# The norm ahead of a depthwise convolution as four GpSimd operations per row, its staging as a copy

## The chip, the cores and the metric

The kernel runs on the eight cores of one Trainium2 chip. The same program runs on every core; no core talks to another. The time of a run is that of the slowest core, in microseconds on the device.

## What is computed

The input is 32 frames of 56 x 56 positions with 96 channels. Four videos of 8 frames each take two cores apiece; a core finishes 4 frames (`OWN = 4`). Two layers follow each other. In each, a token mixer with a residual is followed by a feed-forward network with a residual, and each part is preceded by a norm over the channels without learned scale:

```python
def _ln_c(v, eps=1e-6):
    m = jnp.mean(v, axis=-1, keepdims=True)
    s = jnp.var(v, axis=-1, keepdims=True)
    return (v - m) / jnp.sqrt(s + eps)

x = x + _L0_conv_ref(_ln_c(x), ...)            # focal modulation in space and in time
t = t + _L0_ffn_ref(_ln_t(t), ...)             # 96 -> 384 -> 96, fp8 products, relu
x = x + _L1_conv_ref(_ln_c(x), kernel, alpha, bias)
t = t + _L1_ffn_ref(_ln_t(t), ...)
```

`_L1_conv_ref` is a depthwise 5 x 5 convolution of its normalised input; the result c gives the gate alpha * c + bias, and the mixer returns gate * x + x of the same normalised input. The change is in the norm that makes this input.

## The kernel before

A core works through five stages; a comment-free program with one instruction list for each engine and semaphores between them.

- A: load the frames row by row (R = 28 rows of 2 x 56 = 112 positions), norm, and project to the spatial and temporal contexts.
- B: the depthwise convolutions of layer 0, two channels at a time.
- C, the fused stage: for each row the output projection and residual of layer 0's mixer, layer 0's whole feed-forward network, and the norm ahead of layer 1's convolution.
- G: layer 1's convolution and gate, four channels (a quad) at a time, 24 quads.
- The last stage: layer 1's feed-forward network and the store.

In stage C a Python loop `turns(R, 0, 9, turn)` writes each engine's list: in turn k an engine does one step of several rows, the later steps for earlier rows. The order within a turn is written out by hand. GpSimd's turn is: scale row k-2 into `f_x` (fp8, L314 by way of `norm_scale`); the norm for the convolution of row k-8 (`scale_d`, L1261); add the feed-forward result of row k-6 to the residual stream (`res`, L1259); centre row k-1 into `f_xn` (L310). VectorE's turn (L1126) is: product, the two reciprocals (L306), bias and relu of the hidden layer (L1083, three operations on fp16), bias add (`yb`, L1107, fp16), statistics for the convolution's norm (`bn_d`, L292), the mixer's residual (L1124), statistics for the feed-forward's norm, on odd rows the hidden layer's cast to fp8 (L1092; ScalarE does the even rows), and the product with q (L1114). TensorE's turn (L684) holds among others the transposes of `f_x` (L625) and the products that L1114 waits for (L666).

The norm needs the mean and 1/sd of each of the 112 positions and 4 frames of a row; they lie in `stats` and `st_rstd`, a column for each frame. `scale_d` makes two things: `d_mr`, the mean times 1/sd (L1265, 112 x 4), and `xn1`, the row times 1/sd (L314, 112 x 384, the 1/sd broadcast along the channels). The mean is not yet subtracted in `xn1`, which overlies the tile `second` and is named so in the profile.

In stage G GpSimd stages a quad: it reads 4 channels of all 112 slabs (28 rows x 4 frames) out of `xn1`, so with a stride of 96 elements, subtracts `d_mr`, and writes `g_x` (L1289, 112 x 448). Between the stagings it zeroes the edge columns of the next quad's band weights (`cut_gw`, L325) after their DMA has landed; five band buffers are in flight, and SP loads the next when TensorE is through with the buffer. So GpSimd's list is cut 0, stage 0, cut 1, stage 1 and so on. TensorE's `conv` (L572) waits for both, ScalarE makes the gate, and VectorE multiplies with `g_x` (L1145) and adds to the residual (L1151). GpSimd's list enters stage G when the last norm is done (`after_C`).

Of the kernel before, what the change touches and what calls it, by code (L numbers as in the profile page):

```python
# [18 lines left out]
ALU = mybir.AluOpType  # L19
ACT = mybir.ActivationFunctionType  # L20
AX = mybir.AxisListType
F32 = mybir.dt.float32
# [6 lines left out]
OWN = 4  # L29
W = 56  # L30
R = W // 2
POS = 2 * W
SLABS = R * OWN
# [12 lines left out]
NS = SLABS  # L46
# [15 lines left out]
BANDS = 3  # L62
# [4 lines left out]
def metaformer(nc, x, strips, frame_taps, weights, ffn_weights_in, constants, out):  # L67
# [5 lines left out]
    def place(name, shape, dt):  # L73
        size = {F32: 4, F16: 2, FP8: 1}[dt]
        for d in shape[1:]:
            size *= d
        t = nc.alloc_sbuf_tensor_at(name, shape, dt, offset=cursor[0])
        cursor[0] += size + (-size) % 32
        return t
# [27 lines left out]
    sgate = place("sgate", [POS, 2, NS], F32)  # L107
    sums = place("sums", [POS, C, OWN], F32)
    g3_cols = place("g3_cols", [C, OWN, CG + 1], F32)
    d_mr = place("d_mr", [POS, SLABS], F32)  # L110
    phase_base = cursor[0]


# [63 lines left out]
    with ExitStack() as ctx:  # L177
# [39 lines left out]
        nA, nD = Norm("a"), Norm("d")  # L217
# [94 lines left out]
        def norm_scale(pool, s, n, src, dst, count=OWN, **cast):  # L312
            pool.wait_ge(s.rstd, n + 1)
            nc.gpsimd.tensor_tensor(dst, src, wide(st_rstd[:, s.slot + n % s.depth, 0:count], count), ALU.mult, **cast).then_inc(s.normed, 1)  # L314
# [855 lines left out]
        def _(pool):  # L1170
# [87 lines left out]
                pool.wait_ge(sF[l].yb, n + 1)  # L1258
                nc.gpsimd.tensor_tensor(x_row(n), x_row(n), f_y[:, n % DEPTH], ALU.add).then_inc(sF[l].out, 1)  # L1259

            def scale_d(n):  # L1261

                i = nD.slot + n % 2
                pool.wait_ge(nD.rstd, n + 1)
                nc.gpsimd.tensor_tensor(d_mr[:, OWN * n:OWN * n + OWN], moment(i, 1, OWN), st_rstd[:, i, 0:OWN], ALU.mult).then_inc(nD.centred, 1)  # L1265
                pool.wait_ge(c_trt, n + 1)
                pool.wait_ge(nD.centred, n + 1)
                norm_scale(pool, nD, n, x_row(n), xn1[:, OWN * n:OWN * n + OWN, :])

            def turn(k, c):  # L1270
                f = layer(0, c)
                c(scale_f, k - 2)
                c(scale_d, k - 8)
                f(res, k - 6)
                c(centre_f, k - 1)
            turns(R, 0, 9, turn)
# [8 lines left out]
            for i in range(QUADS):  # L1285

                if i - BANDS + 1 > 0:
                    pool.wait_ge(g_mul, i - BANDS + 1)
                nc.gpsimd.tensor_tensor(g_x[:, i % BANDS], xn1[:, :, 4 * i:4 * i + 4].rearrange("p s g -> p g s"),  # L1289
                                        d_mr[:].unsqueeze(1).to_broadcast([POS, 4, NS]), ALU.subtract).then_inc(g_x_in, 1)  # L1290
                cut_gw(i + 1)
            after_G(pool)

# [75 lines left out]
```

## Time and profile before

| what | us |
|---|---|
| time of the runs, median (lowest to highest of 3) | 669.96 (668.18 to 675.74) |
| the profiled execution's own time | 666.65 |
| its span, slowest core (cores 650.6 to 664.7) | 664.7 |
| busy: TensorE, VectorE, ScalarE, GpSimd | 599.4, 542.3, 443.6, 392.5 |
| L314 into `xn1` (`second`): 28 operations | 25.5, mean 0.911 |
| L1265 (`d_mr`): 28 operations | 6.1, mean 0.218 |
| L1289 (`g_x`): 24 operations | 32.8, mean 1.368 |

The span runs from the first to the last instruction of the slowest core, core 1 here; the run's time has a little more around it. The profile calls the engines PE (TensorE; PEld its weight loads), DVE (VectorE), ACT (ScalarE), POOL (GpSimd) and SP. L1265 is line 1265 of the kernel; where a helper issues the instruction the line is the helper's, so that L314 stands for three norms, told apart by the tile that they write. A row of a timeline has the start (us from the span's start), the duration, the engine, the line, the operation, output <- inputs, output and input shapes, the count, and in brackets how long the engine had been idle and whose result ended that.

### The profile page before, as it was taken

The page shows a single profiled execution, that of the slowest core. Times are in us where ns is not written, and L with a number is a line of the kernel's source. Part 1 is how long each engine was busy: PE and PEld are TensorE (multiplying, and loading weights), DVE is VectorE, ACT ScalarE, POOL GpSimd, SP SyncE. Part 2 cuts the span into 40 slices and gives each one's busy share as a digit, 9 for nine tenths or more (in the row PEclk, how much of TensorE's full clock was granted, in tenths as well). Part 3 has the DMA queues.
Part 4 walks back from the last instruction along what each step waited for, and adds up shares of the span by engine and source line. Part 5 has one row for each costly group of instructions (what it writes and reads, how often), then busy time and mean ns, then how long its engine had stood idle before and what let it go on. Part 6 is the DMA issues. An engine that isn't in the chain of part 4 may idle for free. (4 is left out here: it accounts for less than half of the span.)

```text
span 664.7 us, 14830 instructions; the slowest of 8 cores (650.6 to 664.7 us)
## 1 busy us (share of the span) xinstructions
PE 599.4 (90%) x5028; PEld 506.1 (76%) x5028; DVE 542.3 (82%) x1468; ACT 443.6 (67%) x850; POOL 392.5 (59%) x455
## 2 busy tenths in 40 slices
PE   5999999999999999999989999999968997668763
PEld 5988888888888888888868877777658997334442
DVE  4754567459999999999987999999973656999996
ACT  3653456577777777777736888888752222699895
POOL 5331234146888888888733688888887664022335
PEclk9985799999999999999999999999959999585676
DMA  6464654714665454445016622222105994012223
GB/s 180 144 182 117 183 191 138 236 48 124 187 163 148 123 128 125 124 126 129 24 42 161 180 74 73 67 72 74 33 2 138 230 236 95 1 41 54 53 53 93
DMA packets 36967, 76.33 MB, mean 115 GB/s; under 512 B 16314, under 2 KB 24954, under 8 KB 36766
## 3 DMA queue, kind: packets, MB, share of 16 engines
q1 hardware_dynamic: 36718, 69.76, 39.6%
q10 hardware_dynamic: 176, 5.64, 2.3%
q8 instruction: 41, 0.67, 0.4%
q14 instruction: 32, 0.26, 0.1%
HBM read 65.75 MB, written 15.28 MB: 122 GB/s over the span
## 5 line engine op out<-in xcount | busy, mean ns | idle before, releaser
L1259 POOL TENSOR_TENSOR spat<-spat,f_y 112x384 f32<-112x384 f32 x56 | 54.0, 965 | 76.4 <-DVE f_y L1107 76.4
L314 POOL TENSOR_TENSOR a_x<-a_x,st_rstd 112x768 f32<-112x768 f32 x28 | 41.1, 1469 | 81.3 <-DVE st_rstd L306 81.3
L642 PEld LDWEIGHTS ps<-w2q,f_h 128*128 128x128 fp8e5 x672 | 41.5, 114 | 53.4 <-issue 30.4
L642 PE MATMUL ps<-w2q,f_h 128*128 128x96 fp8e5 x672 | 48.1, 235 | 25.3 <-ACT f_y L881 21.2
L1207 POOL TENSOR_TENSOR p1t<-g1t,tgate 64x392 f32<-64x392 f32 x48 | 48.7, 1015 | 32.4 <-DVE acct L1034 21.9
L572 PE MATMUL ps<-g1s,b_w 112*112 112x108 f32 (+1 forms) x576 | 65.7, 264 | 0.7 <-DVE spat L1023 0.7
L572 PEld LDWEIGHTS ps<-g1s,b_w 112*112 112x112 f32 x576 | 61.6, 178 | 5.8 <-issue 5.8
L518 PEld LDWEIGHTS ps<-w_all,a_xB 97*128 97x128 f32 x392 | 52.8, 208 | 15.7 <-issue 15.7
L572 PE MATMUL ps<-g_x,g_w 112*112 112x108 f32 (+1 forms) x576 | 59.3, 263 | 3.1 <-POOL g_x L1289 2.0
L867 ACT ACTIVATE f_h<-ps 128x1344 f16<-128x1344 f32 x47 | 60.6, 1289 | 1.3 <-PE ps L633 0.6
L572 PEld LDWEIGHTS ps<-g_x,g_w 112*112 112x112 f32 x576 | 57.7, 178 | 4.8 <-issue 4.3
L301 ACT ACTIVATE st_rstd<-stats,cols 112x4 f32<-112x4 f32 (+1 forms) x112 | 31.0, 296 | 39.3 <-DVE stats L292 38.9
L633 PE MATMUL ps<-f_xT,w1q 96*128 96x448 fp8e5 x168 | 52.1, 428 | 3.4 <-ACT f_h L867 2.5
L518 PE MATMUL ps<-w_all,a_xB 97*128 97x99 f32 x392 | 52.5, 290 | 1.8 <-DVE second L961 1.8
L292 DVE BATCH_NORM_STATS2 stats<-spat 112x6 f32<-112x192 f32 x168 | 51.5, 348 | 1.8 <-POOL spat L1259 0.8
L1083 DVE TENSOR_SCALAR f_h<-f_h,b1q 128x448 f16<-128x448 f16 x141 | 52.1, 423 | 1.0 <-ACT f_h L867 0.9
L1040 DVE TENSOR_TENSOR second<-acct,ps 64x196 f32<-64x196 f32 x96 | 49.5, 516 | 0.7
L914 ACT ACTIVATE ps<-ps,cols,gate_in 112x448 f32<-112x448 f32 x24 | 16.7, 697 | 47.9 <-PE ps L572 47.9
L1217 POOL TENSOR_TENSOR p2t<-g2t,tgate 64x392 f32<-64x392 f32 x48 | 48.7, 1014 | 0.0
L961 DVE COPY second<-ps 128x396 f32<-128x396 f32 (+1 forms) x56 | 28.3, 515 | 21.2 <-PE ps L518 19.4
L794 ACT ACTIVATE b_tx<-second 128x392 f32<-128x392 f32 x48 | 44.6, 929 | 0.0
L1197 POOL TENSOR_TENSOR b_su<-b_su,cols 56x232 f32<-56x232 f32 x48 | 39.1, 816 | 5.5 <-ACT b_su L789 5.5
(122 smaller groups left out, 1692.3 us busy)
## 6 DMA issues: line engine op xcount, KB each, us to landing
b_w<-strip_copies SPq DMA_DIRECT2D x24, 593.2 KB, 5.6
g_w<-strip_copies SPq DMA_DIRECT2D x24, 593.2 KB, 7.8
b_w<-strip_copies SPq DMA_DIRECT2D x24, 397.2 KB, 5.3
a_x<-in_x SPq DMA_DIRECT2D x28, 336.0 KB, 3.7
q_scratch<-a_q SPq DMA_DIRECT2D x28, 168.0 KB, 2.8
c_q<-q_scratch SPq DMA_DIRECT2D x28, 168.0 KB, 2.3
c_x<-in_x SPq DMA_DIRECT2D x28, 168.0 KB, 2.3
y<-spat SPq DMA_DIRECT2D x28, 168.0 KB, 2.8
```

The costliest lines, as they stand in the source:

```text
L292: op = nc.vector.bn_stats(stats[:, s.slot + n % s.depth, i, :], src[:, 2 * i:2 * i + 2, :].rearrange("p t c -> p c t"))
L518: mm = nc.tensor.matmul(ps[:, A_T[h], CG * (b - lo):CG * (b - lo) + CG], a_xB[:, n % 2, TP * b:TP * b + TP], wft[:, :], start=True, stop=True)
L572: mm = nc.tensor.matmul(o[:, lo:hi], w[:, POS * (1 - off):POS * (2 - off)], rhs[:, lo + off * OWN:hi + off * OWN], start=(i == 0), stop=(i ...
L633: mm = nc.tensor.matmul(ps[:, f_bank(l, n) + m, 0:HALF], w1q[l][:, 128 * m:128 * m + 128], f_xT[:, n % DEPTH, :], start=True, stop=True)
L642: mm = nc.tensor.matmul(ps[:, F_Y, C * j:C * j + C], f_h8[:, n % 2, HALF * m + POS * j:HALF * m + POS * j + 128], w2q[l][:, m, :], start=( ...
L794: nc.scalar.activation(b_tx[:, p % 2], t_block_cols(p, TP), ACT.Copy).then_inc(b_tx_in, 1)
L867: nc.scalar.activation(h16_slot(l, n), ps[:, f_bank(l, n):f_bank(l, n) + HB, 0:HALF], ACT.Copy).then_inc(sF[l].h16, 1)
L1040: op = nc.vector.tensor_tensor(temp[0:OWNP, :, 2 * p + g], acct[0:OWNP, p % 2, g], ps[OWNP * g:OWNP * g + OWNP, B_TM[p % 2], 0:NT], ALU.add)
L1083: op = nc.vector.tensor_scalar(h16_slot(l, n)[:, m, :], h16_slot(l, n)[:, m, :], b1q[l][:, m:m + 1], 0.0, ALU.add, ALU.max)
L1207: nc.gpsimd.tensor_tensor(p1t[0:OWNP, p % 2], g1t[0:OWNP, p % 2], both(tgate[0:OWNP, 0]), ALU.mult).then_inc(b_p1t, 1)
L1217: nc.gpsimd.tensor_tensor(p2t[0:OWNP, p % 2], g2t[0:OWNP, p % 2], both(tgate[0:OWNP, 1]), ALU.mult).then_inc(b_p2t, 1)
L1259: nc.gpsimd.tensor_tensor(x_row(n), x_row(n), f_y[:, n % DEPTH], ALU.add).then_inc(sF[l].out, 1)
```

## The change

`scale_d` becomes `norm_d`. `d_mr` and its tile go, and with them one GpSimd operation per row and the wait between it and the scaling. The scaling of a row is no longer one operation over 112 x 384 with a broadcast operand but four over 112 x 96, one per frame, each of which subtracts the frame's mean and multiplies by its 1/sd, both given as one scalar per partition. The wait for the transposed temporal tile (`c_trt`) now stands ahead of all of it, as the tile `xn1` lies over the temporal data. `xn1` then holds the finished norm, and the staging of a quad is a plain copy with the same access patterns. Nothing on the other engines is edited.

```diff
--- before.py
+++ after.py
@@ -107,7 +107,6 @@
     sgate = place("sgate", [POS, 2, NS], F32)
     sums = place("sums", [POS, C, OWN], F32)
     g3_cols = place("g3_cols", [C, OWN, CG + 1], F32)
-    d_mr = place("d_mr", [POS, SLABS], F32)
     phase_base = cursor[0]
 
 
@@ -1258,19 +1257,20 @@
                 pool.wait_ge(sF[l].yb, n + 1)
                 nc.gpsimd.tensor_tensor(x_row(n), x_row(n), f_y[:, n % DEPTH], ALU.add).then_inc(sF[l].out, 1)
 
-            def scale_d(n):
+            def norm_d(n):
 
                 i = nD.slot + n % 2
                 pool.wait_ge(nD.rstd, n + 1)
-                nc.gpsimd.tensor_tensor(d_mr[:, OWN * n:OWN * n + OWN], moment(i, 1, OWN), st_rstd[:, i, 0:OWN], ALU.mult).then_inc(nD.centred, 1)
                 pool.wait_ge(c_trt, n + 1)
-                pool.wait_ge(nD.centred, n + 1)
-                norm_scale(pool, nD, n, x_row(n), xn1[:, OWN * n:OWN * n + OWN, :])
+                for j in range(OWN):
+                    op = nc.gpsimd.tensor_scalar(xn1[:, OWN * n + j, :], x_row(n)[:, j, :], moment(i, 1, OWN)[:, j:j + 1], st_rstd[:, i, j:j + 1],
+                                                 ALU.subtract, ALU.mult)
+                op.then_inc(nD.normed, 1)
 
             def turn(k, c):
                 f = layer(0, c)
                 c(scale_f, k - 2)
-                c(scale_d, k - 8)
+                c(norm_d, k - 8)
                 f(res, k - 6)
                 c(centre_f, k - 1)
             turns(R, 0, 9, turn)
@@ -1286,8 +1286,7 @@
 
                 if i - BANDS + 1 > 0:
                     pool.wait_ge(g_mul, i - BANDS + 1)
-                nc.gpsimd.tensor_tensor(g_x[:, i % BANDS], xn1[:, :, 4 * i:4 * i + 4].rearrange("p s g -> p g s"),
-                                        d_mr[:].unsqueeze(1).to_broadcast([POS, 4, NS]), ALU.subtract).then_inc(g_x_in, 1)
+                nc.gpsimd.tensor_copy(g_x[:, i % BANDS], xn1[:, :, 4 * i:4 * i + 4].rearrange("p s g -> p g s")).then_inc(g_x_in, 1)
                 cut_gw(i + 1)
             after_G(pool)
 
```

## Rows read from the trace of the kernel before

**Rows 1.** The head of the page: span of the slowest core.

```profile
span 664.7 us, 14830 instructions; the slowest of 8 cores (650.6 to 664.7 us)
```

**Rows 2.** Busy time of each engine (instructions) in two stretches, core 1; then clock, DMA.

```profile
380.00:480.00 100.00, 96.06 (x959) 77.18 (x958) 93.13 (x274) 86.01 (x150) 83.87 (x101) 1.00 0.23 66
489.90:499.60 9.70, 8.38 (x64) 8.01 (x64) 6.29 (x19) 2.05 (x7) 8.79 (x13) 0.65 0.01 3
```

**Rows 3.** GpSimd's timeline of one pair of turns: start, duration, operation, [idle before <-releaser].

```profile
409.23 1.56 POOL L314 TENSOR_TENSOR f_x<-f_xn,st_rstd 112x384 fp8e5<-112x384 f32 x1 [0.83 <-DVE st_rstd L306]
410.75 0.19 POOL L1265 TENSOR_TENSOR d_mr<-stats,st_rstd 112x4 f32<-112x4 f32 x1
411.08 0.82 POOL L314 TENSOR_TENSOR second<-spat,st_rstd 112x384 f32<-112x384 f32 x1
411.86 0.89 POOL L1259 TENSOR_TENSOR spat<-spat,f_y 112x384 f32<-112x384 f32 x1
...
413.76 0.83 POOL L314 TENSOR_TENSOR f_x<-f_xn,st_rstd 112x384 fp8e5<-112x384 f32 x1 [0.23 <-DVE st_rstd L306]
414.55 0.23 POOL L1265 TENSOR_TENSOR d_mr<-stats,st_rstd 112x4 f32<-112x4 f32 x1
414.91 1.01 POOL L314 TENSOR_TENSOR second<-spat,st_rstd 112x384 f32<-112x384 f32 x1
415.88 0.88 POOL L1259 TENSOR_TENSOR spat<-spat,f_y 112x384 f32<-112x384 f32 x1
417.02 1.30 POOL L310 TENSOR_TENSOR f_xn<-spat,stats 112x384 f32<-112x384 f32 x1 [0.26 <-DVE stats L292]
...
419.15 1.56 POOL L314 TENSOR_TENSOR f_x<-f_xn,st_rstd 112x384 fp8e5<-112x384 f32 x1 [0.82 <-DVE st_rstd L306]
```

**Rows 4.** VectorE's and TensorE's timeline of the same pair, the instructions that the argument names.

```profile
409.04 0.80 DVE L1083 TENSOR_SCALAR f_h<-f_h,b1q 128x448 f16<-128x448 f16 x3
...
410.94 0.36 PE L625 MATMUL ps<-ident,f_x 112*128 112x112 fp8e5 x4 [0.30 <-POOL f_x L314]
...
412.13 0.62 DVE L1114 TENSOR_TENSOR c_prod<-ps,c_q 96x448 f32<-96x448 f32 x1 [0.38 <-PE ps L666]
...
413.59 1.38 DVE L1083 TENSOR_SCALAR f_h<-f_h,b1q 128x448 f16<-128x448 f16 x3
...
414.89 0.35 DVE L1107 TENSOR_TENSOR f_y<-f_y,b2q 112x384 f16<-112x384 f16 x1
...
415.55 0.36 PE L625 MATMUL ps<-ident,f_x 112*128 112x112 fp8e5 x4
```

**Rows 5.** TensorE's timeline of the second convolution, core 1.

```profile
501.53 34.23 PE L572 MATMUL ps<-g_x,g_w 112*112 112x112 f32 x336 [2.00 <-POOL g_x L1289]
536.43 15.32 PE L572 MATMUL ps<-g_x,g_w 112*112 112x112 f32 x144 [0.68 <-issue]
552.10 9.87 PE L572 MATMUL ps<-g_x,g_w 112*112 112x112 f32 x96 [0.34 <-issue]
```

**Rows 6.** Line 1265's instructions: nanoseconds at least, median and most; first and last start.

```profile
L1265 POOL TENSOR_TENSOR d_mr<-stats,st_rstd x28: 191/214/316, 381.0 to 498.4; 112x4 f32<-112x4 f32 x28
```

**Rows 7.** Groups by line of GpSimd: count, busy us, mean ns, idle before.

```profile
L325 POOL TENSOR_TENSOR b_w<-b_w,consts 112x48 f32<-112x48 f32 x24 | 21.9, 911 | 0.1
...
L1178 POOL MEMSET a_xT<- 1x448 f32 x2 | 0.9, 466 | 0.1
```

**Rows 8.** GpSimd's timeline where the fused stage ends and the convolution starts.

```profile
498.38 0.20 POOL L1265 TENSOR_TENSOR d_mr<-stats,st_rstd 112x4 f32<-112x4 f32 x1 [0.16 <-DVE st_rstd L306]
498.71 0.82 POOL L314 TENSOR_TENSOR second<-spat,st_rstd 112x384 f32<-112x384 f32 x1
...
500.04 1.34 POOL L1289 TENSOR_TENSOR g_x<-second,d_mr 112x448 f32<-112x448 f32 x1
```

**Rows 9.** GpSimd's timeline in the middle of the second convolution.

```profile
534.69 0.32 POOL L325 TENSOR_TENSOR g_w<-g_w,consts 112x80 f32<-112x80 f32 x1 [1.61 <-DMA g_w<-strip_copies]
```

**Rows 10.** TensorE's timeline of the second convolution, core 0.

```profile
493.16 57.31 PE L572 MATMUL ps<-g_x,g_w 112*112 112x112 f32 x576 [1.61 <-POOL g_x L1289]
```

## The prediction

> **What bounds the kernel now.** I read the page's head first, then the busy time by stage, then the timeline of the stage that the change touches. The slowest core spans 664.7 us [rows 1]; its profiled execution took 666.65 us, so 1.95 us lie around the span, and it stands 3.3 us under the median of the runs shown (669.96). The sum below is made against 666.65 and then carried over to the median.
>
> The change touches two stages. The first, the fused stage of projection and first feed-forward layer, runs its full turns from about 380 to 483 us. There TensorE is busy 96.06 of 100 us, VectorE 93.13 and GpSimd 83.87 [rows 2]: no engine has much room, so the order of waits decides. The timeline of one pair of turns [rows 3] shows it. A pair lasts 9.92 us (scaling into f_x at 409.23 and again at 419.15); the two turns differ because the fp8 cast of the hidden layer alternates between ScalarE and VectorE. GpSimd waits three times in a pair: 0.83 and 0.23 us ahead of f_x, both for VectorE's reciprocal, and 0.26 us ahead of f_xn, for VectorE's statistics: 1.32 us in all. Around it [rows 4] TensorE waits 0.30 us for GpSimd's f_x in the first turn, VectorE then waits 0.38 us for TensorE, and from 412.13 to the next pair VectorE runs without a wait. So the chain is VectorE through the second turn, its reciprocal, f_x on GpSimd, the transpose on TensorE, and back. The norm that is changed is not a link of it; it is in the same queue behind f_x and ahead of the residual add and f_xn.
>
> The second stage is the convolution, from 500 us. TensorE starts when the first staged quad is there, and [rows 5] shows that it then has one stop of 0.68 and one of 0.34 us.
>
> **The norm, per row.** Removed: the small product d_mr, a wait for its own semaphore, and the scaling of 384 columns. From the start of d_mr to the start of the residual add this took 411.86 - 410.75 = 1.11 us in the first turn and 415.88 - 414.55 = 1.33 us in the second, where the scaling took 1.01 instead of 0.82 us beside VectorE's bias add [rows 3, 4]. Added: four operations of 96 columns with two per-partition scalars each. No such form ran on GpSimd, so I bound it. From below: a whole GpSimd operation of 4 columns takes 0.19 us at best [rows 6], and 96 columns at the rate of a pure write (0.466 us for 448 [rows 7], so at most 1.04 ns each) add 0.10, less the 0.04 us by which consecutive operations overlap in [rows 3] (411.08 + 0.82 = 411.90 against a next start of 411.86): 0.25 us. From above, the dearest short operation in the trace: 48 columns in 0.911 us [rows 7], a cut in the stage before. I take the rate of the scaling itself, (0.82 - 0.19) / 380 = 1.66 ns a column: 0.19 + 96 x 1.66 ns - 0.04 = 0.31 us, because that operation is the nearest in kind and in place. Four are 1.24 us: +0.13 us in the first turn; in the second, with the same 0.19 us lost beside the bias add, 1.43 against 1.33, +0.10.
>
> Where does that go? In the first turn into the 0.23 us that GpSimd waits ahead of the second f_x; in the second turn into 0.26 + 0.83. Both hide it, so the pair stays 9.92 us: 0. With less than 0.31 us each nothing is gained either, since f_x starts by VectorE's reciprocal. If the first turn's cover is used up, the second f_x is late; TensorE took it at 415.55 though it was done at 414.59 [rows 3, 4], so another 0.9 us passes before TensorE is late. No wait is added: the wait for the transposed temporal tile now stands ahead of all of the norm, but it is for a transpose eight turns back and long done; behind it in the queue stand the residual add and f_xn. The wait for d_mr's semaphore goes. No DMA is touched, and SP's queue is not. The 448 bytes per partition of d_mr move later tiles; no row ties a duration to that: 0, whichever way.
>
> **The tail of the stage.** From 489.9 to 499.6 us GpSimd is busy 8.79 of 9.70 us [rows 2]: the last rows' norms and residual adds follow each other there, and the last norm ends the stage. It starts 0.16 us after GpSimd came free [rows 8]. So about four norms lie on the path; each was 1.15 to 1.23 us there (498.38 + 0.33 + 0.82 for the last) and becomes 1.24: 4 x 0.01 to 0.09, **+0.2 us**. By the bounds (1.00 and 3.64 us for four) it is -0.6 to +10.
>
> **The staging copy.** Before, a subtraction of 448 columns with one strided input: 1.34 us [rows 8]. Per column that is (1.34 - 0.19) / 444 = 2.59 ns against 1.66 for the packed scaling, so the stride costs 0.93 ns. A copy drops one of two reads; taking half of 1.66 for one read it is 448 x (0.83 + 0.93) ns + 0.19 = 0.98 us, 0.36 less. Bounds: 0.47 (the pure write [rows 7]) and 1.34 or slightly more. One such saving comes at the stage's start, where TensorE waits for the first quad: **-0.36 us**.
>
> Later quads seem free, since GpSimd needs 1.37 + 0.32 us of a quad's 2.5. They are not quite. Each staging stands behind the cut of the same quad's weights, and that cut waits for a DMA (1.61 us at 534.69 [rows 9]); TensorE stopped 0.68 us and went on at 536.43 [rows 5], right after the staging that began behind that cut. So on this core the path is weights landing, cut, staging, matmul, and five bands are in flight: one trip round serves five quads. Core 0 ran its 576 matmul passes in 57.31 us without a stop [rows 10]; this core took 501.53 to 561.97, 60.44 us [rows 5]. Of these 3.1 us a staging 0.36 us shorter can give back at most 24 / 5 x 0.36 = 1.7; as the DMAs may only wait longer, I take half: **-0.9 us**. By the bounds 0 to -3.1.
>
> **Sum:** 0 + 0.2 - 0.36 - 0.9 = -1.1 us, 665.6 on the profile's footing and 669.96 - 1.1 = **668.9 us** beside the median.
>
> **Rivals.**
> *Port turns, slower by less than 1%.* In [rows 4] the three bias-and-relu operations take 0.80 us in the first turn and 1.38 in the second, and f_x is the mirror image, 1.56 and 0.83 [rows 3]: whichever came first made the other wait for a whole operation. Four short operations make four new occasions in the second turn, from 414.55, beside the last relu and the bias add, on VectorE's unbroken stretch. One or two of them ahead of VectorE cost 0.3 to 0.5 us a pair over eleven pairs (turns 8 to 29): +3 to +5.5, so 672 to 675. The Trainium skill, SBUF — State Buffer, section Who interferes with whom, says that VectorE in a two-port mode or with two SBUF inputs and a reading GpSimd operation hold a port pair as an exclusive lock for a whole instruction, first come first served; [rows 3, 4] agree. Against it: d_mr starts at the same place today, and the relu behind it is not visibly held.
> *Re-phasing, faster.* If the norm exceeds its 0.23 us cover, the second f_x comes behind the relus; VectorE's second turn loses 0.58 us (1.38 - 0.80), but f_x costs GpSimd 0.73 more. Its pair is then 9.92 - 1.32 + 0.73 + 2 x 0.25 = 9.83: some -1 us, 668. Only if GpSimd were short as well could both turns last 4.6 us (the scaling of f_x at 409.23 to the next at 413.76 is 4.5): 0.7 x 11 = -7.7, with the convolution's part 661.
> *GpSimd becomes the bound, slower.* The place is the four operations; a norm that is longer than today by more than 0.66 us (half of 1.32), 4 x 0.47 us, makes every pair longer. With D the excess over 1.22 us: 22 x (D - 0.66) + 4 x D - 1.3. It passes +6.7 us at D = 0.87, 0.52 us an operation; at 0.60 us (D = 1.18) +14.8, 685; at 0.911 us (D = 2.42) +47, 717. For it: the fetch of the scalars is unpriced here, and a third of today's cheap 0.19 us for each of two columns would already make 0.44. Against: the 4-column operation, with its two reads and a write to set up, is cheap. The Trainium skill, GPSIMD Engine Reference, section Performance pitfalls for Q7 kernels, charges about 102 cycles for each small read command; by that, an estimate, two scalars would put an operation near 0.48 us and the time near 672. No row here shows it.
> *It doesn't do what it says.* The copy, still strided, costs what the subtraction did: the convolution's 1.3 us stay away, 670.3.
>
> **Numbers.** Forecast 0.46; port turns 0.17; re-phasing 0.12, of which 0.04 at its far end; GpSimd the bound, past its 0.52 us, 0.18; copy no cheaper 0.07. A measurement of this kernel can tell about 1% from no change. Within 1%: 0.46 + 0.17 + 0.08 + 0.07, less 0.02 for port turns at more than two operations: 0.76. Slower 0.20, faster 0.04. Range: from 664, the forecast with the cheapest copy and norm and part of the re-phasing, to 680, the GpSimd bound at some 0.56 us; outside lie 0.13 above and 0.04 below, and the rest of 2 in 10 is run to run spread.
>
> **What would show it.** After: four operations a row on GpSimd near 0.35 us each, f_x still starting on the reciprocal, the pair still 9.92 us; the copy near 1 us, TensorE's first convolution 0.3 us sooner after the last norm, and its convolution stretch below 60.4 us. Wrong if the waits ahead of f_x vanish from the table of waits (GpSimd the bound), if the relu group's mean changes (ports), or if an operation takes 0.5 us and more.

## The result, and the profile after

The changed kernel takes 703.05 us (median of 6 runs, 700.09 to 717.81) where the kernel before takes 670.46 beside it (6 runs): the ratio is 1.0476, with a 95% interval of 1.0430 to 1.0521. The prediction said 668.9 us and no change. The profiled execution took 701.44 us, with a span of 699.3. Ratios leave runs out in which a die was slowed down; where few were left, the interval is wide, and the length of the fused stage within a core is compared instead.

That length is the steadiest measure here. From the first scaling into `f_x` to the first cut of the convolution's weights a core took 145.9 to 146.7 us before and 174.7 to 175.0 us after, on all eight cores. The other terms, as means over the eight cores: the stage starts at 348.7 us before and 348.6 after, the convolution's matmuls take 58.6 and 60.4 us, what follows them 103.2 and 103.0. The mean span grew by 29.3 us (658.8 to 688.1), so **the fused stage with its 28.1 us is nearly the whole loss**.

Groups by line of the kernel after, core 3, whose lines are one lower than before from the removed tile on (busy us, mean ns of one, idle before and whose result ended it):

```profile
L1266 POOL TENSOR_SCALAR second<-spat,stats,st_rstd 112x96 f32<-112x96 f32 x112 | 88.4, 799 | 0.0
L1082 DVE TENSOR_SCALAR f_h<-f_h,b1q 128x448 f16<-128x448 f16 x141 | 73.9, 577 | 1.2 <-ACT f_h L866 1.1
...
L313 POOL TENSOR_TENSOR f_x<-f_xn,st_rstd 112x384 fp8e5<-112x384 f32 x28 | 24.6, 877 | 8.0 <-DVE st_rstd L305 6.3
L1289 POOL COPY g_x<-second 112x448 f32<-112x448 f32 x24 | 23.2, 968 | 4.9 <-DVE ps L1144 4.9
```

The norm was 25.5 + 6.1 us of GpSimd's time and is 88.4: four operations of 0.80 us where the prediction had 0.31. GpSimd's idle time ahead of `f_x`, 17.0 us before, is 8.0, most of it before the stage has filled up. The copy is 0.97 us. VectorE's relu went from 0.423 to 0.577 us though nothing of it was edited. In the profile's chain of work that ended last, the norm heads the list of lines:

```profile
POOL second L1266 11%; PE ps L571 9%; PE ps L517 5%; DMA a_x<-in_x 5%; DVE spat L1022 4%; DVE second L1039 4%; DVE acct L1033 4%; DVE f_x L1100 3%; POOL f_x L313 3%; DVE stats L291 3%; PE ps L492 3%; PE ps L508 3%; DVE p1s L1012 3%; POOL f_xn L309 3%; POOL spat L1258 3%
```

A pair of turns on GpSimd after the change, core 0 (start, duration, operation), which answers to [rows 3]:

```profile
395.10 0.83 POOL L313 TENSOR_TENSOR f_x<-f_xn,st_rstd 112x384 fp8e5<-112x384 f32 x1
395.91 2.90 POOL L1266 TENSOR_SCALAR second<-spat,stats,st_rstd 112x96 f32<-112x96 f32 x4
398.78 0.88 POOL L1258 TENSOR_TENSOR spat<-spat,f_y 112x384 f32<-112x384 f32 x1
399.62 0.86 POOL L309 TENSOR_TENSOR f_xn<-spat,stats 112x384 f32<-112x384 f32 x1
400.56 0.82 POOL L313 TENSOR_TENSOR f_x<-f_xn,st_rstd 112x384 fp8e5<-112x384 f32 x1
401.37 3.60 POOL L1266 TENSOR_SCALAR second<-spat,stats,st_rstd 112x96 f32<-112x96 f32 x4
404.94 0.88 POOL L1258 TENSOR_TENSOR spat<-spat,f_y 112x384 f32<-112x384 f32 x1
```

No row has a bracket: GpSimd waits for nobody any more. Its queue sums up to the pair, which lasts 11.62 us instead of 9.92. The others wait for it. TensorE's and VectorE's timeline of the same core in the second turn:

```profile
401.53 0.36 PE L624 MATMUL ps<-ident,f_x 112*128 112x112 fp8e5 x4 [0.24 <-POOL f_x L313]
```

```profile
399.29 2.23 DVE L1082 TENSOR_SCALAR f_h<-f_h,b1q 128x448 f16<-128x448 f16 x3
...
403.35 0.84 DVE L1091 CAST f_h<-f_h 128x1344 fp8e5<-128x1344 f16 x1
```

TensorE waits for `f_x` in both turns now (0.59 and 0.24 us). The three relus, 0.80 and 1.38 us in [rows 4], take 2.17 and 2.23: all of GpSimd's `f_xn` and `f_x` now fall beside them. And the second block is 0.7 us longer than the first, as one of its four operations stands beside VectorE's cast (the dearest single one took 1.49 us, the median 0.68).

At the end of the stage the last norms stand one behind the other, core 0:

```profile
521.36 0.88 POOL L1258 TENSOR_TENSOR spat<-spat,f_y 112x384 f32<-112x384 f32 x1
522.23 2.68 POOL L1266 TENSOR_SCALAR second<-spat,stats,st_rstd 112x96 f32<-112x96 f32 x4
524.89 0.87 POOL L1258 TENSOR_TENSOR spat<-spat,f_y 112x384 f32<-112x384 f32 x1
525.75 5.35 POOL L1266 TENSOR_SCALAR second<-spat,stats,st_rstd 112x96 f32<-112x96 f32 x8
531.34 0.32 POOL L324 TENSOR_TENSOR g_w<-g_w,consts 112x80 f32<-112x80 f32 x1 [0.23 <-POOL second L1266]
```

From the last `f_x` to that cut it is 26.1 us, before 16.7. So the 28.1 us are, but for rounding, 11 pairs x 1.70 = 18.7 and a tail of 9.5.

### The profile page after: what moved, and what is told of

Read it like the earlier page. It is cut to its first block, busy times and chain, and to the rows that moved or that the text cites. A ratio compares the mean times of both kernels' runs of the same rounds, so it can differ in the third digit from the quotient of the medians.

```text
span 699.3 us, 14886 instructions; the slowest of 8 cores (681.5 to 699.3 us)
## 1 busy us (share of the span) xinstructions
PE 612.5 (88%) x5028; PEld 513.0 (73%) x5028; DVE 561.7 (80%) x1468; ACT 444.1 (64%) x850; POOL 428.3 (61%) x511
## 4 chain that ended last, share of the span: by engine, by line
DVE 35%; PE 27%; POOL 19%; issue 12%; DMA 5%; ACT 2%; POOLq 0%; SPq 0%; DVEq 0%; ACTq 0%
POOL second L1266 11%; PE ps L571 9%; PE ps L517 5%; DMA a_x<-in_x 5%; DVE spat L1022 4%; DVE second L1039 4%; DVE acct L1033 4%; DVE f_x L1100 3%; POOL f_x L313 3%; DVE stats L291 3%; PE ps L492 3%; PE ps L508 3%; DVE p1s L1012 3%; POOL f_xn L309 3%; POOL spat L1258 3%
## 5 line engine op out<-in xcount | busy, mean ns | idle before, releaser
L1266 POOL TENSOR_SCALAR second<-spat,stats,st_rstd 112x96 f32<-112x96 f32 x112 | 88.4, 799 | 0.0
L641 PEld LDWEIGHTS ps<-w2q,f_h 128*128 128x128 fp8e5 x672 | 43.0, 116 | 53.3 <-issue 30.2
L1082 DVE TENSOR_SCALAR f_h<-f_h,b1q 128x448 f16<-128x448 f16 x141 | 73.9, 577 | 1.2 <-ACT f_h L866 1.1
L641 PE MATMUL ps<-w2q,f_h 128*128 128x96 fp8e5 x672 | 49.7, 240 | 24.0 <-ACT f_y L880 18.6
L571 PEld LDWEIGHTS ps<-g_x,g_w 112*112 112x112 f32 x576 | 58.6, 182 | 10.9 <-issue 10.9
L632 PE MATMUL ps<-f_xT,w1q 96*128 96x448 fp8e5 x168 | 54.2, 442 | 2.8 <-ACT f_h L866 1.9
L913 ACT ACTIVATE ps<-ps,cols,gate_in 112x448 f32<-112x448 f32 x24 | 16.7, 697 | 49.5 <-PE ps L571 49.5
L291 DVE BATCH_NORM_STATS2 stats<-a_x 112x6 f32<-112x192 f32 x112 | 32.1, 349 | 18.3 <-DMA a_x<-in_x 18.1
```

Of the source, the lines that this page charges most:

```text
L291: op = nc.vector.bn_stats(stats[:, s.slot + n % s.depth, i, :], src[:, 2 * i:2 * i + 2, :].rearrange("p t c -> p c t"))
L571: mm = nc.tensor.matmul(o[:, lo:hi], w[:, POS * (1 - off):POS * (2 - off)], rhs[:, lo + off * OWN:hi + off * OWN], start=(i == 0), stop=(i ...
L632: mm = nc.tensor.matmul(ps[:, f_bank(l, n) + m, 0:HALF], w1q[l][:, 128 * m:128 * m + 128], f_xT[:, n % DEPTH, :], start=True, stop=True)
L641: mm = nc.tensor.matmul(ps[:, F_Y, C * j:C * j + C], f_h8[:, n % 2, HALF * m + POS * j:HALF * m + POS * j + 128], w2q[l][:, m, :], start=( ...
L1082: op = nc.vector.tensor_scalar(h16_slot(l, n)[:, m, :], h16_slot(l, n)[:, m, :], b1q[l][:, m:m + 1], 0.0, ALU.add, ALU.max)
L1266: op = nc.gpsimd.tensor_scalar(xn1[:, OWN * n + j, :], x_row(n)[:, j, :], moment(i, 1, OWN)[:, j:j + 1], st_rstd[:, i, j:j + 1], ALU.subtr ...
```

## The experiments

"Pair" is the mean period of two turns in the steady part, "stage" the length defined above. The kernel before has 9.92 and 146.6 us, the kernel after 11.62 and 174.75.

### Which half of the change: norm_only and copy_only

```diff
 norm_only, against after: the copy is a subtraction again, of zeros
+            nc.gpsimd.memset(d_mr[:], 0.0).then_inc(nD.centred, 1)
...
-                nc.gpsimd.tensor_copy(g_x[:, i % BANDS], xn1[:, :, 4 * i:4 * i + 4]...)
+                nc.gpsimd.tensor_tensor(g_x[:, i % BANDS], xn1[:, :, 4 * i:4 * i + 4]..., d_mr[:]..., ALU.subtract)
 copy_only, against before: the staging is the copy, the norm stays
```

> The changed kernel with the staging put back to a subtraction (of zeros, set once), so that the norm alone is changed. If the whole loss lies in the four operations of the norm: as long as the changed kernel, 1.045 to 1.055 of the kernel before (700 to 707 us). If the copy gave back what the prediction booked for it (0.36 us at the start and up to 1.7 behind late weights), 1 to 2 us longer than the changed kernel; if the weights' DMAs eat it, within 0.5 us of it.

> The kernel before with the staging as a copy and nothing else; the subtraction of the mean is left out of the computation. The copy takes 0.97 us instead of 1.37. Theory of the prediction: 0.36 us sooner at the first quad and some 0.9 us behind late weights: 0.998 of the kernel before (669 us). Rival, the weights' DMAs take back all of it: 1.000 (670.5 us), the first convolution 0.4 us sooner after the last norm, the convolution's stretch as long as before.

norm_only has the whole loss: pair 11.62, stage 174.75 us (the run gave no ratio). copy_only has none: 0.9997 [0.9947, 1.0047], stage 146.5. Its copy is short, and TensorE's first product of the convolution starts 1.34 us behind the first cut instead of 1.77, on all eight cores. Most of what the later copies save turns into waits of the cut for its weights (core 1):

```profile
L1289 POOL COPY g_x<-second 112x448 f32<-112x448 f32 x24 | 23.3, 971 | 3.5 <-DVE ps L1145 3.4
...
L325 POOL TENSOR_TENSOR g_w<-g_w,consts 112x80 f32<-112x80 f32 x24 | 7.7, 320 | 21.7 <-DMA g_w<-strip_copies 21.4 <-POOL second L314 0.2
```

On this core the cut waited 17.9 us for DMAs before and waits 21.4 here; as a mean over the cores its idle time grew from 14.7 to 21.3 us, 6.6 of the 9.5 us that 24 shorter copies free. The convolution took 57.8 us against 58.6 as a mean over the cores; relu_first and relu_first_no_wait below, with the convolution of the kernel before, have 58.8 and 58.3, so a gain of up to 0.8 us is possible and not shown.

### What one operation costs: bench, bench_steps and bench_pairs

Idle GpSimd operations stand behind the kernel's last work, where no other engine disturbs them.

```diff
+            for _ in range(4):
+                nc.gpsimd.tensor_scalar(dst(96), src(96), mean, scale, ALU.subtract, ALU.mult)
+            for _ in range(2):
+                nc.gpsimd.tensor_scalar(dst(384), src(384), 0.5, 2.0, ALU.subtract, ALU.mult)
...
```

> The kernel before, with a row of GpSimd operations on idle tiles added after its last residual add, when VectorE has nothing left to do; the outputs are unchanged and only the durations of the added operations count. They are: subtract-and-multiply with two per-partition scalars on 96, 48 and 384 columns, the same with two constants on 96 and 384, a multiplication by one per-partition scalar on 96, a product with a broadcast operand on 96 and 384, a copy of 96 and of 384. The question is what makes one operation of the new norm cost 0.68 us instead of the 0.31 us predicted. Fetching two per-partition scalars: 96, 48 and 384 columns with scalars cost 0.68, about 0.60 and about 1.1 us, and with constants 96 columns cost about 0.35. Two arithmetic steps on each column, (0.68 - 0.19) / 96 = 5.1 ns: 48 columns 0.44, 384 columns 2.15 us, constants no cheaper, one scalar and one step near 0.4. A dear start of this operation whatever its operands: 48 columns 0.6, constants 0.68. The product on 96 columns should take 0.35 us in all three.

> The kernel before with further idle GpSimd operations behind its last residual add, only their durations count: on 96 and on 384 columns, a multiplication by one per-partition scalar, by a constant; subtract a constant and multiply by a scalar; add and multiply constants; multiply and add with two scalars. Subtract-and-multiply with two scalars grew by 3.34 ns a column, twice the product's 1.67. If each arithmetic step costs a pass of 1.67 ns: one step 1.67 ns a column, 0.21 + 0.16 = 0.37 us on 96 columns with a constant. If the form itself costs 3.34 ns a column: one step costs what two do, 0.53 us. If each fetched scalar costs 0.075 us: one scalar and one constant 0.61 us on 96 columns, two scalars 0.68, whatever the operations.

> The kernel before with idle GpSimd operations behind its last residual add, only their durations count, 96 and 384 columns each: add and multiply with two scalars; multiply and subtract with two; subtract and multiply with two (0.68 and 1.65 us before); add and add with two; multiply and add with constants (add and multiply with constants had 0.28 and 0.52, multiply and add with two scalars 0.43 and 0.67, subtract and multiply with constants 0.53 and 1.51). If a subtraction anywhere makes the operation slow, 3.34 ns a column: rows 2 and 3 slow, the others 0.84 ns a column. If only some named pairs are fast (multiply with add, add with multiply): row 4 slow as well. If the scalars are what is slow in add and multiply: row 1 at 0.68.

Groups of bench (L1307 and L1311 are the change's form at 96 and 384 columns; L1313 and L1323 the same with constants; L1317 the product of which the prediction took its rate):

```profile
L1311 POOL TENSOR_SCALAR second<-f_xn,stats,st_rstd 112x384 f32<-112x384 f32 x4 | 6.5, 1646 | 0.0
L1323 POOL TENSOR_SCALAR second<-f_xn 112x384 f32<-112x384 f32 x2 | 3.0, 1507 | 0.0
L1307 POOL TENSOR_SCALAR second<-f_xn,stats,st_rstd 112x96 f32<-112x96 f32 x4 | 2.7, 684 | 0.0
L1313 POOL TENSOR_SCALAR second<-f_xn 112x96 f32<-112x96 f32 x4 | 2.0, 535 | 0.0
...
L1325 POOL TENSOR_TENSOR second<-f_xn,st_rstd 112x384 f32<-112x384 f32 x2 | 1.6, 832 | 0.0
L1317 POOL TENSOR_TENSOR second<-f_xn,st_rstd 112x96 f32<-112x96 f32 x4 | 1.3, 350 | 0.0
```

Alone, the change's operation takes 0.68 us. The slope between 96 and 384 columns is (1646 - 684) / 288 = 3.34 ns a column; the product's is (832 - 350) / 288 = 1.67. Two scalars instead of constants add 684 - 535 = 0.15 us an operation, whatever its width (1646 - 1507 = 0.14). Groups of bench_pairs (two scalars each: L1308 add and multiply, L1310 multiply and subtract, L1312 subtract and multiply, L1314 add and add):

```profile
L1310 POOL TENSOR_SCALAR second<-f_xn,st_rstd,stats 112x384 f32<-112x384 f32 x2 | 3.3, 1651 | 0.0
L1312 POOL TENSOR_SCALAR second<-f_xn,stats,st_rstd 112x384 f32<-112x384 f32 x2 | 3.3, 1650 | 0.0
L1314 POOL TENSOR_SCALAR second<-f_xn,stats,st_rstd 112x384 f32<-112x384 f32 x2 | 3.3, 1650 | 0.0
...
L1308 POOL TENSOR_SCALAR second<-f_xn,stats,st_rstd 112x384 f32<-112x384 f32 x2 | 1.3, 660 | 0.0
...
L1308 POOL TENSOR_SCALAR second<-f_xn,stats,st_rstd 112x96 f32<-112x96 f32 x2 | 0.8, 420 | 0.0
```

**Of the forms tried, the price hangs on the pair of operators.** Add and multiply runs at (660 - 420) / 288 = 0.83 ns a column; each of the other three pairs runs at 3.3. In bench_steps multiply and add is as cheap (428 and 668 ns), and a single multiplication by a scalar costs 526 and 1248 ns, 2.5 ns a column: less arithmetic, three times the slope. The Trainium skill, GPSIMD Engine Reference, section Performance pitfalls for Q7 kernels, puts a dependent chain of fp32 operations at 4 cycles an element. At the 1.2 GHz that the same page uses in its section Elementwise — side-by-side cycle accounting, an estimate, that is 3.33 ns; the slope of subtract and multiply agrees. No run shows that a chain is the reason: add and multiply joins two steps as well, at 0.83.

### Operator, scalars or number of operations, in place: constants, one_wide, four_tt and add_mean

```diff
 constants, against after
-  nc.gpsimd.tensor_scalar(xn1[...], x_row(n)[:, j, :], moment(i, 1, OWN)[:, j:j + 1], st_rstd[:, i, j:j + 1], ALU.subtract, ALU.mult)
+  nc.gpsimd.tensor_scalar(xn1[...], x_row(n)[:, j, :], 0.5, 2.0, ALU.subtract, ALU.mult)
 one_wide, against after: one operation for the four frames
+  nc.gpsimd.tensor_scalar(xn1[...], x_row(n), moment(i, 1, OWN)[:, 0:1], st_rstd[:, i, 0:1], ALU.subtract, ALU.mult)
 four_tt, against before: the scaling as four products, d_mr stays
+  nc.gpsimd.tensor_tensor(xn1[...], x_row(n)[:, j, :], st_rstd[:, i, j:j + 1].to_broadcast([POS, C]), ALU.mult)
 add_mean, against after
-  ..., ALU.subtract, ALU.mult)
+  ..., ALU.add, ALU.mult)
```

> The changed kernel with two constants in place of the mean and 1/sd, so that the norm is not normalised; four operations as in the changed kernel, without the fetch of two scalars. By themselves they take 0.51 us instead of 0.67. Theory: the fetch is 0.15 of the 0.37 us by which the prediction missed; the block is some 2.1 to 2.6 us, the excess 0.9 to 1.2, GpSimd still short of idle time: a pair of 10.5 to 10.9 us, 1.015 to 1.03. Rival, that the loss hangs on the scalars (a read of stats and st_rstd that VectorE and ScalarE write): at most 1.01.

> The changed kernel with the norm as one subtract-and-multiply of 384 columns by the first frame's scalars; the scalars of the other three frames are left out. Measured by itself such an operation takes 1.63 us, so the block is 1.63 us instead of 1.11 (first turn), an excess of 0.5 us like that of the four products (0.44) but with one operation instead of four. Theory that a longer block displaces the operations behind it into VectorE's: a pair of turns near 10.5 us as with the four products, 1.006 to 1.014. Rival, that the number of operations costs: pair back at 9.92 us, 0.998 to 1.003.

> The kernel before with its scaling of 384 columns cut into four products of 96 columns, one per frame; the small product and the staging stay. It has the same number of operations at the same place as the changed norm, but of the cheap kind. Theory that GpSimd's queue is the bound by its total time: four of 0.31 us, 1.6 us for the block instead of 1.22, an excess of 0.35 us that the waits ahead of the f_x scalings hide: 1.000 to 1.004 (670 to 673 us), GpSimd still waiting for VectorE's reciprocal. Rival, four occasions to hold the ports against VectorE are what costs: relus longer than 0.42 us in the mean and 1.01 or more (677 us and up).

> The changed kernel with one word changed, the mean added instead of subtracted, so the norm is not the norm. Measured by themselves a multiplication and an addition with two scalars take 0.43 us on 96 columns where subtract and multiply take 0.68. Theory: the pair of operators is what the prediction's step lacked; the block falls to about 1.65 us, like the one wide operation's, and the fused stage from 174.75 to 154 to 157 us: 1.008 to 1.02. Rival, that four operations with scalars cost 0.7 us in this place whatever they compute: 174.75 us and 1.045.

| kernel | a row's norm on GpSimd, us | pair | stage | ratio [interval] |
|---|---|---|---|---|
| before | 1.11, 1.33 | 9.92 | 146.6 | 1 |
| four_tt | 1.55, 1.76 | 10.48 | 154.4 | 1.0116 [1.0023, 1.0209] |
| one_wide | 1.64, 1.76 | 10.61 | 155.9 | 1.0202 [1.0057, 1.0347] |
| add_mean | 1.62, 1.83 | 10.60 | 156.7 | 1.0132 [0.9993, 1.0272] |
| constants | 2.08, 2.08, 2.64, 2.14 | 10.52 | 157.6 | 1.0261 [1.0191, 1.0331] |
| after | 2.90, 3.60 | 11.62 | 174.75 | 1.0476 [1.0430, 1.0521] |

add_mean differs from after in one operator, with the same scalars, operands and count, and its operation falls from 0.80 to 0.46 us on average in place:

```profile
L1266 POOL TENSOR_SCALAR second<-spat,stats,st_rstd 112x96 f32<-112x96 f32 x112 | 50.1, 459 | 0.0
```

18.1 of the 28.1 us go with it. The number of operations is not the cause: one_wide issues one and loses as much as four_tt and add_mean with four. (A norm's time runs to the next operation in the first two rows and to its own end in the others, which adds some 0.03 us; constants repeats after four turns.)

### Only GpSimd's time: idle_work

```diff
 against before, ahead of the scaling
+                for e in range(2):
+                    nc.gpsimd.tensor_tensor(spare[:, u:u + 336], six, st_rstd[:, i, 0:1].to_broadcast([POS, 336]), ALU.mult)
```

> The kernel before with two more products of 336 columns per row on GpSimd, written to an idle tile, ahead of the scaling; nothing reads them. They add 1.42 us to the block. Theory that it is only GpSimd's time that counts: the pair is at least 5.18 (the other GpSimd work of a pair in the changed kernel) + 2.53 + 2.75 = 10.46 us, plus collisions: 10.5 to 11.0, and 4 x 1.42 us in the tail: 1.016 to 1.027. Rival, that the subtract-and-multiply form or its number costs beyond its time: at most 1.01.

The kernel before with 1.42 us of products a row on a tile that nobody reads: 1.0457 [1.0326, 1.0588], pair 11.61, stage 173.05. From `d_mr` to the residual add its norm takes 2.97 us as a mean of four turns, against 3.22 in the kernel after and 1.22 before. So the loss doesn't need the new operation; it needs only that GpSimd is busy for about as long.

### The forecast's own price: four_products

four_tt shows a loss with GpSimd still waiting 0.83 us in each pair. Was there any free cover? Here the norm costs what the prediction said; it leaves out the subtraction of the mean.

```diff
 against after
-  nc.gpsimd.tensor_scalar(xn1[...], x_row(n)[:, j, :], moment(i, 1, OWN)[:, j:j + 1], st_rstd[:, i, j:j + 1], ALU.subtract, ALU.mult)
+  nc.gpsimd.tensor_tensor(xn1[...], x_row(n)[:, j, :], st_rstd[:, i, j:j + 1].to_broadcast([POS, C]), ALU.mult)
```

> The changed kernel with each of a row's four operations a product with 1/sd over 96 columns, in the form measured at 0.35 us; the subtraction of the mean is left out. In four_tt four such products stood for 1.25 us in the first turn and 1.43 in the second, which with no product of the means and no wait ahead of them is the block that the prediction forecast (1.24 and 1.43). So this is the forecast's own norm, at the forecast's own price. The prediction's cover (the waits of GpSimd hide +0.13 and +0.10 us): a pair of 9.92 us, a fused stage of 146.6 to 147, a ratio of 1. The theory that GpSimd's displaced operations hold up VectorE from the first tenths on: four_tt, 0.44 us longer a turn, gave 0.55 us a pair; by that share 0.1 to 0.2 us a pair here, 10.0 to 10.1, stage 148 to 149, unless a threshold lies between. The rival by which the number of separate operations, not their sum, disturbs VectorE: a pair near 10.4 as in four_tt, stage 153 to 154. Tail as before, 16.5 to 17 us.

Core 1, GpSimd and then VectorE, a pair:

```profile
412.22 1.56 POOL L313 TENSOR_TENSOR f_x<-f_xn,st_rstd 112x384 fp8e5<-112x384 f32 x1 [0.82 <-DVE st_rstd L305]
413.75 1.25 POOL L1266 TENSOR_TENSOR second<-spat,st_rstd 112x96 f32<-112x96 f32 x4
414.96 0.88 POOL L1258 TENSOR_TENSOR spat<-spat,f_y 112x384 f32<-112x384 f32 x1
415.80 0.82 POOL L309 TENSOR_TENSOR f_xn<-spat,stats 112x384 f32<-112x384 f32 x1
416.76 0.83 POOL L313 TENSOR_TENSOR f_x<-f_xn,st_rstd 112x384 fp8e5<-112x384 f32 x1
417.54 1.43 POOL L1266 TENSOR_TENSOR second<-spat,st_rstd 112x96 f32<-112x96 f32 x4
```

```profile
412.04 0.80 DVE L1082 TENSOR_SCALAR f_h<-f_h,b1q 128x448 f16<-128x448 f16 x3
...
416.58 1.47 DVE L1082 TENSOR_SCALAR f_h<-f_h,b1q 128x448 f16<-128x448 f16 x3
417.97 0.50 DVE L1106 TENSOR_TENSOR f_y<-f_y,b2q 112x384 f16<-112x384 f16 x1
```

The blocks are 1.25 and 1.43 us (forecast 1.24 and 1.43), yet the pair is 10.16 on seven cores, and the stage 149.0 to 149.3. The first turn hides its part as forecast: GpSimd's wait ahead of the second `f_x` shrinks from 0.23 to 0.14 us (415.80 + 0.82 to 416.76), and that `f_x` starts 4.54 us behind the first, 4.53 before. What grew is VectorE's second turn: relus 1.47 instead of 1.38 and the bias add 0.50 instead of 0.35, 0.24 us together, which is the whole growth of the pair. Beside them stand the products themselves, from 417.54 on. Before, `d_mr` and the wait behind it kept the wide scaling back until the relus were all but over (414.91 in [rows 3], the relus' end 414.97 in [rows 4]); with both gone, the first product starts 0.78 us behind the start of `f_x` instead of 1.15. four_tt, which keeps both, has its bias add at 0.34 (core 1). On core 6 the same program ran the old pair of 9.92 us (stage 146.4): there the slow relus stand in the other turn (1.91 us, and 0.79 in the turn with the cast), and VectorE has no wait for TensorE, where it has 0.39 us on core 1. So more than one order of meetings can hold, with different lengths. The ratio, 1.0116 [1.0009, 1.0223], rests on two runs, and in its profile the stage began 4.2 us later than before on average (352.9), so I take the 2.7 us of the stage as its price.

The Trainium skill, SBUF — State Buffer, section Who interferes with whom, says that when VectorE is in a two-port mode, whichever of it and GpSimd issues first has the port pair that they share for its whole instruction. The trace agrees in kind: in four_tt, where the operations behind the norm are moved back, `f_xn` falls beside the relus and the residual add beside the cast (core 1).

```profile
413.35 1.67 DVE L1083 TENSOR_SCALAR f_h<-f_h,b1q 128x448 f16<-128x448 f16 x3
...
416.84 1.11 DVE L1092 CAST f_h<-f_h 128x1344 fp8e5<-128x1344 f16 x1
```

1.67 for 1.38 and 1.11 for 0.84 make 0.56 us, and the pair grew by 0.56.

### Can the order be mended: relu_first, four_relu and relu_first_no_wait

```diff
 relu_first (against before) and four_relu (against four_tt): VectorE's turn
+                f(relu, k - 4)
                 f(rstd_f, k - 2)
                 c(rstd_d, k - 8)
-                f(relu, k - 4)
 relu_first_no_wait, besides: d_mr behind the scaling, and no wait between them
```

> The kernel before with one step moved in VectorE's turn of the fused stage: bias and relu ahead of the two reciprocals instead of behind them. The f_x scaling, which starts by the reciprocal, then begins when the relus are over. Theory that the ports are what makes the relus of the second turn take 1.38 us instead of 0.80: both turns near 0.8, the pair shorter by up to 0.6 us, 0.990 to 0.997 of the kernel before. Rival, that the later start of f_x makes TensorE wait instead (it already waits 0.30 us in the first turn): 1.000 to 1.005.

> The four products of 96 columns per row together with bias and relu ahead of the reciprocals on VectorE. The four products alone made the fused stage (first f_x scaling to first cut of the convolution's weights) 154.35 us instead of 146.6, the moved relu alone 143.5. Theory that the 0.44 us of extra block cost nothing by themselves, and that the loss came from operations displaced into VectorE's relus and cast: here the relus are over when f_x starts and GpSimd has about 0.9 us of idle time a turn, so the stage stays near 143.5 to 145 us: 0.995 to 1.000. Rival, that GpSimd's longer queue is what costs: 143.5 + 7.8 = 151 us, 1.006 to 1.012.

> The kernel before with bias and relu ahead of the reciprocals on VectorE, and on GpSimd the small product behind the scaling, with no wait between the two. The first shortened the fused stage by 3.1 us; the second takes 0.13 us off each norm, of which the last four lie on the path of the tail. Expected: a fused stage of 142.8 to 143.5 us, 0.993 to 0.997 of the kernel before. Rival, that the later start of a row's end product or the spread between the cores swallows it: 0.998 to 1.002.

With the relus ahead of the reciprocals they no longer start together with `f_x`: 0.82 and 0.97 us in the two turns, `f_x` 0.83 in both, pair 9.60, stage 143.5, so 3.1 us less than before. The total doesn't tell it: 0.9985 [0.9931, 1.0039]. four_relu has 1.0070 [1.0023, 1.0117], pair 10.28, stage 153.4: moving the relus gives back only 1 us of four_tt's 7.8, as the displaced `f_xn` now meets them. I had expected the excess to hide, and it did not. relu_first_no_wait has a shorter norm than relu_first and a longer pair (9.77, stage 144.9, ratio 0.9986 [0.9944, 1.0028]). So less work on GpSimd can cost time too, by the same shifting of meetings.

### The mean negated ahead, so that the cheap pair does: negated_mean

```diff
 against after
+                nc.gpsimd.tensor_scalar(d_mr[:, n % 2], moment(i, 1, OWN), -1.0, 0.0, ALU.mult, ALU.add).then_inc(nD.centred, 1)
...
+                pool.wait_ge(nD.centred, n + 1)
...
-  ..., moment(i, 1, OWN)[:, j:j + 1], st_rstd[:, i, j:j + 1], ALU.subtract, ALU.mult)
+  ..., d_mr[:, n % 2, j:j + 1], st_rstd[:, i, j:j + 1], ALU.add, ALU.mult)
```

> The changed kernel's result by another form: one GpSimd operation of 4 columns negates the means (multiply by -1, add 0), then four operations add the negated mean and multiply by 1/sd; the staging is the copy. The block is about 0.3 + 1.65 = 2.0 us, an excess of 0.8 over the kernel before. Theory: far shorter than the changed kernel but not back at the kernel before, a fused stage of 155 to 161 us, 1.010 to 1.03. Rival, that the fast form hides as the prediction had it: 147 us, 0.997 to 1.003.

1.0200 [1.0121, 1.0279], pair 10.16, stage 155.1: 19.7 of the 28.1 us come back. The norm is 2.17 us (0.21 for the negation, 0.17 of wait, 1.79 for four), still 0.8 to 1.1 us longer than before, and the tail keeps 5.2 us of it (21.9 us). The pair is shorter than add_mean's although its norm is longer, once more by other meetings.

### The convolution's cold start: after_warm

```diff
-        WARM_A, WARM_B, WARM_C, WARM_G = 8, 16, 4, 20
+        WARM_A, WARM_B, WARM_C, WARM_G = 8, 16, 4, 60
```

`WARM_G` is the number of idle products that TensorE runs between the fused stage and the convolution.

> The changed kernel with 60 instead of 20 matmuls on constants ahead of the second convolution, so that TensorE does not stand idle through the 9 to 10 us in which GpSimd finishes the last norms. Theory: in the changed kernel the granted clock was 0.50 for the first 5 us of the convolution, and that is why its stretch grew from 58.6 to 60.4 us in the mean of the cores although the copy is shorter; with the matmuls it is 57.5 to 58.5 us, the fused stage stays at 174.75, the time falls by 2 to 3 us, ratio 1.040 to 1.047. Rival, that the stretch grew because the weights land later: it stays at 60.4.

Windows of core 2 in after (length, busy us and count of TensorE, its weight loads, VectorE, ScalarE, GpSimd; granted clock, DMA share, GB/s), and its TensorE timeline:

```profile
515.00:524.00 9.00, 5.14 (x28) 5.17 (x28) 0.00 (x0) 0.24 (x1) 6.11 (x11) 0.50 0.00 0
524.00:527.00 3.00, 3.00 (x30) 3.00 (x29) 0.63 (x1) 0.89 (x2) 1.24 (x2) 0.89 0.63 170
```

```profile
502.92 6.92 PE L469 MATMUL ps<-consts 128*128 128x128 f32 x40
518.86 41.31 PE L571 MATMUL ps<-g_x,g_w 112*112 112x112 f32 x390 [9.02 <-POOL g_x L1289]
```

The longer tail lets the warming products run out 9.0 us ahead of the first staged quad (before, 1.65 us on this core), and the convolution starts at half clock, 1.2 GHz: 28 products in 5.14 us are 184 ns each. after_warm on the same core:

```profile
518.00:524.00 6.00, 6.00 (x62) 6.00 (x62) 1.08 (x2) 1.40 (x2) 3.60 (x6) 1.00 0.33 96
```

62 products in 6.00 us are 97 ns each, at the full clock; 28 x 87 ns = 2.4 us are saved on this core. The mean stretch of the convolution falls from 60.4 to 58.8. The ratio 1.0414 [1.0342, 1.0486] overlaps with that of after, so the clock's effect is shown in the stage and not in the total.

## Why the prediction was wrong, step by step

**The norm, per row: mis-sized.** This is the step that failed. It took the rate of the product, 1.66 ns a column, and came to 0.31 us an operation. The product's rate was right (1.67 alone); its carrying over was not. Alone the operation costs 0.68 us: against the 0.35 of a 96-column product 0.16 more from the slope (96 x 1.67 ns), 0.15 from the two scalars, 0.02 left over. In place it is 0.80. Both ends that the prediction kept, 0.25 and 0.911, hold for the mean (the dearest single operation took 1.49); it chose between them by kind of operation, and what mattered, which two operators are joined and what two scalars cost, was in no row.

**GpSimd becomes the bound: this rival happened.** Its place and its signs are those of the trace: the waits ahead of `f_x` shrank from 17.0 to 8.0 us and are gone from the steady pair, GpSimd's queue sets the pair, TensorE waits for `f_x`. Its formula comes near the total, in part by luck: the norm is 2.90 and 3.60 us in a pair, a mean excess over 1.22 of D = 2.03, which gives 22 x 1.37 + 4 x 2.03 - 1.3 = +37 us against +32.6 measured. Term by term it is +30.1 for the pairs, where 18.7 were measured, +8.1 for the tail (9.5), and -1.3 for a convolution that grew. The pair's term took the rest of GpSimd's work as fixed. That fell from 6.16 us a pair (9.92 less 1.32 of waits and 2.44 of norms) to 5.18 (11.62 less 2.87 and 3.57 of norms), since `f_x` and `f_xn` now take 0.82 and 0.86 us in both turns and no longer 1.56 and 1.30 in one of them; 11 x 0.98 = 10.8 us are most of the difference. It was given 0.18 because the fetch of the scalars was thought to be the only risk.

**Both waits hide it: true of one turn only, even at the forecast's price.** four_products costs what was forecast and loses 0.24 us a pair and 2.7 us a stage on seven cores of eight. The first turn's wait hid its share; in the second turn the norm's own products come to stand beside VectorE's last relu and bias add and hold up VectorE, which [rows 4] show without a wait there. That is the rival of port turns, by its place (the second turn's relus and bias add) and nearly by its size (0.3 to 0.5 us a pair forecast). So of the 28.1 us, 2.7 belong to this step and, by difference, some 25 to the price.

**The tail: +0.2 forecast, +9.5 measured**, inside the bound of +10 that was kept. Again the price, and the count: the forecast took four of the norms behind the last `f_x` to be on the path; with the longer operation all seven stand in one unbroken queue.

**The staging copy: right in size, its worth shown in part.** 0.98 us forecast, 0.97 measured. Of the 1.3 us forecast for it, the 0.36 at the stage's start are there: 0.43 us on every core. The other 0.9 are not settled: the convolution's mean stretch in copy_only is 0.8 us shorter, about what such means differ by, and the cuts' waits took up most of the saving, as the prediction feared when it halved the term. In the changed kernel the convolution grew by 1.8 us instead, mostly from a start at half clock that the longer tail brought and the prediction did not have: after_warm gets 1.6 of them back.

What stays open: where each of VectorE's and GpSimd's instructions meets the other is read from the traces, and how long each is held was not separated by a run; nor were the reason for the operators' different rates and the reason why one core of four_products kept the old pair.

## What to carry to other kernels

Price an elementwise GpSimd operation by its exact form: the two operators joined, scalars or constants, one operation at two widths, measured alone; a cheaper-looking form can have four times the slope. An idle stretch of an engine whose operations and the busiest engine's hold each other up is not free cover: ask beside what the new operations, and those behind them that move, come to stand. Where runs differ by a per cent at the start of a stage, compare the length of the stage within each core, and only then the total.

## What the runs showed of the hardware that was not expected

- GpSimd, 112 partitions of fp32: 0.84 ns a column for a copy (272 and 514 ns at 96 and 384 columns), 0.83 for add and multiply and for multiply and add; 1.67 for a product of two tensors; 2.5 for one multiplication by a scalar; 3.3 for subtract and multiply, multiply and subtract, add and add. Negating the mean ahead made the four operations of the norm cheaper by more than a microsecond a row.
- Two per-partition scalars add 0.15 us to an operation at 96 columns and 0.14 at 384.
- One program on eight cores held two different steady rhythms (pairs of 10.16 us on seven cores and 9.92 on one) through the whole stage.
